# Four-layer gated cross-attention on one core: where the attention outputs are transposed and projected in PSUM

## The chip, the cores and the metric

The kernel runs on 1 core of one Trainium2 chip, in one launch. The metric is the device time of the launch in microseconds. Before the change the median of 3 runs is 848.34 us (847.66 to 849.76).

## What is computed

The reference is a stack of four gated layers on `x` of shape 16 x 128 x 128 (16 batches, 128 tokens, width 128), with a context of the same shape. Each layer is a cross-attention with 16 heads of size 8, and an MLP:

```python
x = x + jnp.tanh(g_xattn[0]) * _L0_xattn_ref(_layernorm(x), ctx_1024, ctx_1024, ...)
x = x + jnp.tanh(g_ffn[0]) * _L0_ffn_ref(_layernorm(x), ...)        # 8 experts, top 2, and a shared one
x = x + jnp.tanh(g_xattn[1]) * _L1_xattn_ref(_layernorm(x), ctx_1024, mask_BxS2_if1, ...)
x = x + jnp.tanh(g_ffn[1]) * _L1_ffn_ref(_layernorm(x), ...)        # weights of 8 bits, SiLU
x = x + jnp.tanh(g_xattn[2]) * _L2_xattn_ref(_layernorm(x), ctx_1024, ctx_1024, mask_BxSxS2_if1, ...)
x = x + jnp.tanh(g_ffn[2]) * _L2_ffn_ref(_layernorm(x), ...)        # fixed point, weights of 4 bits
x = x + jnp.tanh(g_xattn[3]) * _L3_xattn_ref(ctx_1024, _layernorm(x), mask_BxS2_bk1, ...)
x = x + jnp.tanh(g_ffn[3]) * _L3_ffn_ref(_layernorm(x), ...)        # int8 product
```

Each attention is softmax(q k^T / sqrt(8)) v over the 128 keys of the same batch, for each of 16 heads, and then a 128 x 128 output projection.

## The kernel before, in words

Every engine has its own instruction stream, written out by hand, with semaphores between them. The attention of layer L ("stage L" below) is a software pipeline. A unit is a batch b and a quarter j of the heads (4 heads, one PSUM bank of 512 columns); a stage has 64 units, and one step n of the loop for each, with 19 more steps to drain (23 in stages 2 and 3). In step n an engine does what is due for several batches at once; the lags at lines 69 and 70 say what. For batch b:

- Step 4b + j, TensorE: score products L755 (with mask products L754 in stage 2) into bank n % 2. VectorE: row maxima of them, negated, L1695 (`row_maxima`); TensorE's next score products but one wait for them.
- Step 4b + 5, TensorE: the maxima of the batch are transposed into bank 7 (L899 in stages 0 and 1, L897 in stages 2 and 3, the "near" stages). Step 4b + 6: ScalarE writes their high part (L1284 or L1279), and VectorE the low part (`low`, L146), which reads both bank 7 and the high part.
- In stages 2 and 3 the parts go as rows into the stacked queries SQ by four DMAs that GpSimd issues for each batch (L654), and everything after that is four steps later (`wait`).
- Step 4b + 8 + j, TensorE: the transposed scores, less the maxima (L826, and L828 with the maxima in stages 0 and 1) into bank 2 or 3; ScalarE: the exponential L1315 one step behind in its turn.
- From step 4b + 10, in every second step, TensorE: 16 + 16 value products L840 into bank 4 + b % 2. Step 4b + 13, ScalarE copies that bank out (L1322, semaphore `oc_cp`).
- Step 4b + 15: TensorE transposes it into bank 6 (L889), VectorE takes the reciprocals of the sums (L1785), and in step 4b + 16 the quotients ON (L1791).
- Step 4b + 18, TensorE: ON is transposed (L906) into columns 128 to 255 of bank 7. Step 4b + 19, ScalarE copies it out (L1291). Step 4b + 20, TensorE: the projection L860 into columns 256 to 383 of bank 7. Step 4b + 21, VectorE: the update of X from there (L1725, `x_done`), and one step later its statistics (L1719).

Inside a step TensorE's order is: scores, transposed scores, projection, value products, L889, transposes of maxima, L906, and then whatever projection of queries, keys or values is due. VectorE's is: low part, statistics, update, row maxima, and then the rest. ScalarE's is: high part, copy L1291, projections' sums, exponential, copy L1322.

No two engines may be at one PSUM bank at the same time, so bank 7 with its three users is guarded by semaphores:

```python
                    b = due(n, NT_LAG)
                    if b is not None:
                        pe.wait_ge(max_done, units0 + b * 4 + 4)
                        if b >= 4 + wait // 4:
                            pe.wait_ge(x_done, batches0 + b - 3 - wait // 4)
```

and at L903 and L905 the transpose of the outputs waits for the low parts of all batches whose maxima are in the bank by then (`nm_lo`), and for the update of the batch before.

SyncE issues the loads of the stacked keys and queries, SK (L440) and SQ (L390), five slots of them; a slot is loaded again when its transposed scores are done. GpSimd issues those of batches 1 and 3 (`first_stacks`), the rows of L654, and computes where it is free. SQ is zeroed by a GpSimd memset of 128 x 5120 (`zero_stacks`, L516) at the start, after stage 0 and in the MLP after stage 2; rows outside a quarter's own 32 are not written by any load. After stage 0 the memset waits for the last transposed scores (L587), and `ZEROED` counts the memsets that the loads wait for. In steps 68, 69 and 72 of stage 0 VectorE already normalises for the experts (`expert_normed`, L1650).

Of the kernel before, what the change touches and what calls it, by code (L numbers as in the profile page):

```python
# [35 lines left out]
P = 128  # L36
NB = 16
# [25 lines left out]
UNITS = NB * 4  # L63
# [5 lines left out]
NT_LAG, L_LAG = 5, 6  # L69
# [34 lines left out]
def block_turn(c, r):  # L104

    return NC + SHARED * c + r
ZEROED = (1, 2, 2, 3)

# [80 lines left out]
def flamingo(nc, a, out):  # L189
    with ExitStack() as ctx:  # L190
# [43 lines left out]
        ID = sb("ID", [P, P])  # L234
# [161 lines left out]
        def _(sp):  # L396
# [45 lines left out]
            for L in range(NL):  # L442
# [14 lines left out]
                wait_written(query_job(L, 0))  # L457
                sp.wait_ge(zeroed, ZEROED[L])
                for b in (0, 2):
# [36 lines left out]
        def _(pool):  # L496
            order = SelfOrder(pool, pool_self)

            def first_stacks(L):

                seen, job = UNITS * L, query_job(L, 0)
                if L > 0:
                    pool.wait_ge(pv_done, seen)
                for j in (job, job - 1):
                    pool.wait_ge(p_put[j % 2], 48 * (j // 2 + 1))
                pool.wait_ge(zeroed, ZEROED[L])
                for b in FIRST:
                    stack_queries(pool, L, b, first_in[b // 2])
# [77 lines left out]

            pool.wait_ge(st_done, UNITS)  # L587
            zero_stacks()
            pool.wait_ge(xb_done, NC)
# [75 lines left out]
            for i in range(5):  # L665
                pool.wait_ge(gm_part, i + 1)
                pool.partition_all_reduce(SCAL[:, 8 + i:9 + i], SCAL[:, i:i + 1], P, ABSMAX).then_inc(gm_all, 1)
                if i == 0:
                    pool.wait_ge(st_done, 3 * UNITS)
                    zero_stacks()  # L670
                if i == 1:
# [21 lines left out]
        def _(pe):  # L693
# [88 lines left out]
            def attention(L):  # L782
# [49 lines left out]
                def values(n):  # L832
# [3 lines left out]
                    if j == 0 and b >= 2:  # L836
                        pe.wait_ge(oc_cp, batches0 + b - 1)
                    for g in range(NG):
                        at = ((L % VL * NB + b) * NH + NG * g + j) * (DK + 1)
# [4 lines left out]
                for n in range(STEPS + wait):  # L844
# [13 lines left out]
                    if b is not None:  # L858
                        pe.wait_ge(ot_cp, batches0 + b + 1)
                        pe.matmul(bank[7][:, 2 * P:3 * P], OT[:, b % 2, :], WO[:, L, :], start=True, stop=True  # L860
                                  ).then_inc(y_done, 1)
# [30 lines left out]
                    if b is not None:  # L892
                        pe.wait_ge(max_done, units0 + b * 4 + 4)
                        if b >= 4 + wait // 4:
                            pe.wait_ge(x_done, batches0 + b - 3 - wait // 4)
                        if L in NEAR:
# [4 lines left out]
                    if b is not None:  # L901
                        pe.wait_ge(on_done, batches0 + b + 1)
                        pe.wait_ge(nm_lo, batches0 + min(b + 4 + wait // 4, NB))  # L903
                        if b >= 1:
                            pe.wait_ge(x_done, batches0 + b)  # L905
                        pe.transpose(bank[7][:, P:2 * P], ON[:, b % 2, :], ID[:]).then_inc(ot_done, 1)  # L906
                    c = chunk_at(OWN_V, n)
# [295 lines left out]
        def _(act):  # L1203
# [57 lines left out]
            def attention(L):  # L1261
# [9 lines left out]
                for n in range(STEPS + wait):  # L1271
# [15 lines left out]
                    if b is not None:  # L1287
                        act.wait_ge(ot_done, batches0 + b + 1)
                        if b >= 2:
                            act.wait_ge(y_done, batches0 + b - 1)  # L1290
                        act.copy(OT[:, b % 2, :], bank[7][:, P:2 * P]).then_inc(ot_cp, 1)  # L1291
                    c = chunk_at(T_STEPS[L], n - 1)
# [171 lines left out]
        def _(dve):  # L1464
# [238 lines left out]
            def attention(L):  # L1703
# [3 lines left out]
                for n in range(STEPS + wait):  # L1707
                    b = due(n, L_LAG)
                    if b is not None:
# [11 lines left out]
                    if b is not None:  # L1721
                        dve.wait_ge(y_done, batches0 + b + 1)
                        if L < 2:
                            dve.wait_ge(xb_done, NC * L + b // BC + 1)
                        dve.scalar_tensor_tensor(out=X[:, b, :], in0=bank[7][:, 2 * P:3 * P], scalar=TG[:, L:L + 1],  # L1725
                                                 in1=X[:, b, :], op0=ALU.mult, op1=ALU.add).then_inc(x_done, 1)
# [567 lines left out]
```

## Time and profile before

| | us |
|---|---|
| median of 3 runs | 848.34 |
| the profiled execution, whole | 849.29 |
| its span, first to last instruction | 847.50 |
| TensorE busy (matmul), share of the span | 676.5 (80%) |
| VectorE busy | 667.8 (79%) |
| ScalarE busy | 535.3 (63%) |
| GpSimd busy | 248.1 (29%) |

Stage 0 lies at 36 to 160 us of the span, the experts behind it up to 362, stage 1 at 362 to 480, its MLP to 516, stage 2 at 516 to 636, its MLP to 730, stage 3 at 730 to 836. In the page's names PE is TensorE (PEld its weight loads), DVE VectorE, ACT ScalarE, POOL GpSimd and SPq the queue of SyncE. In a row of waits, "A L1 <- B L2: t, k, m" says that engine A stood idle before its line L1 until engine B's line L2 was through, t us in all, in k places, m at most. In a timeline the bracket gives the idle time ahead of the instruction and what ended it; "issue" is time for which the profile shows no releaser. Busy time is an average over unlike parts, so it is read stage by stage.

### The profile page before, as it was taken

What the parts mean: (1) busy time and instruction counts of PE and PEld (TensorE: products, weight loads), DVE (VectorE), ACT (ScalarE), POOL (GpSimd) and SP (SyncE); (2) the same over time, 40 slices, a digit from 0 to 9 for tenths busy, and PEclk for the clock granted to TensorE, in tenths of its full rate; (3) what the DMA queues carried; (4) which work ended last, traced back from release to release, by engine and by line L of the source; (5) the groups of instructions that cost most, each with busy time, mean ns of one, the idle gap of its engine ahead of it and who ended that gap; (6) DMA issues with size and microseconds to landing.
All of it is one profiled execution on the core that took longest, in us unless ns stands there. A gap on an engine that the chain in (4) does not pass through costs nothing. (4 is left out here: it accounts for less than half of the span.)

```text
span 847.5 us, 22579 instructions
## 1 busy us (share of the span) xinstructions
PE 676.5 (80%) x8680; PEld 516.4 (61%) x8680; DVE 667.8 (79%) x1741; ACT 535.3 (63%) x943; POOL 248.1 (29%) x324
## 2 busy tenths in 40 slices
PE   0488899699999999969978877999979307588782
PEld 0366687467777776758867666888864106266661
DVE  5898876887788898888797386766768997778977
ACT  2355687699999999926755650666555444166670
POOL 4641186200000020012378262433412300334433
PEclk9999999999999999999999998999998758789995
DMA  6486320100000101023320102233110000223201
GB/s 244 129 252 190 97 78 3 26 2 2 2 1 2 33 14 33 2 101 85 83 77 15 26 19 57 66 87 82 29 27 1 0 0 12 64 60 73 54 4 50
DMA packets 90716, 46.21 MB, mean 55 GB/s; under 512 B 72809, under 2 KB 87570, under 8 KB 90226
## 3 DMA queue, kind: packets, MB, share of 16 engines
q1 hardware_dynamic: 83874, 38.22, 16.2%
q0 software_dynamic: 6736, 6.55, 2.8%
q8 instruction: 70, 1.15, 0.5%
q14 instruction: 36, 0.29, 0.1%
HBM read 30.80 MB, written 16.65 MB: 56 GB/s over the span
## 5 line engine op out<-in xcount | busy, mean ns | idle before, releaser
L1315 ACT ACTIVATE PR<-bank 128x512 f32<-128x512 f32 x256 | 151.4, 593 | 119.7 <-PE bank L828 63.5
L1695 DVE TENSOR_REDUCE NM<-bank 128x4 f32<-128x512 f32 x256 | 172.6, 678 | 25.3 <-PE bank L755 23.5
L826 PE MATMUL bank<-SQ,SK 128*128 128x128 f16 x1024 | 132.3, 221 | 0.2 <-ACT PR L1315 0.2
L755 PE MATMUL bank<-SK,SQ 128*128 128x128 f16 x1024 | 112.7, 225 | 23.8 <-DVE NM L1695 15.1
L146 DVE SCALAR_TENSOR_TENSOR REGION<-REGION,HS 128x512 f16<-128x512 f32 x144 | 104.5, 762 | 29.5 <-ACT REGION L1359 28.6
L1352 ACT ACTIVATE REGION<-bank,EXPERTS 128x512 f32<-128x512 f32 x144 | 108.3, 779 | 5.9 <-PE bank L698 5.0
L755 PEld LDWEIGHTS bank<-SK,SQ 128*128 128x128 f16 x1024 | 81.9, 102 | 44.9 <-DVE NM L1695 16.4
L654 POOL DMA_DIRECT2D SQ<-NMR x128 | 69.7, 546 | 129.2 <-DVE NMR L146 119.4
L696 PE MATMUL bank<-REGION 128*128 128x128 f16 x576 | 98.4, 219 | 4.4 <-DVE REGION L146 4.2
L1359 ACT ACTIVATE REGION<-REGION,EXPERTS 128x512 f16<-128x512 f32 x144 | 100.4, 727 | 0.0
L698 PE MATMUL bank<-REGION 128*128 128x128 f16 x576 | 98.3, 219 | 0.0
L697 PE MATMUL bank<-REGION 128*128 128x128 f16 x576 | 98.3, 219 | 0.0
L826 PEld LDWEIGHTS bank<-SQ,SK 128*128 128x128 f16 x1024 | 93.3, 99 | 1.7 <-issue 1.0
L840 PE MATMUL bank<-PR,VAF 128*32 128x128 f32 x2048 | 83.7, 280 | 0.8 <-ACT PR L1315 0.8
L828 PE MATMUL bank<-NHL,SELW 128*128 128x128 f16 x512 | 71.5, 220 | 0.0
L696 PEld LDWEIGHTS bank<-REGION 128*128 128x128 f16 x576 | 56.3, 98 | 11.0 <-DVE REGION L146 7.8
L572 POOL TENSOR_TENSOR X<-X,GBO 128x512 f32<-128x512 f32 x8 | 10.9, 1371 | 174.9 <-DVE REGION L1666 174.8
L697 PEld LDWEIGHTS bank<-REGION 128*128 128x128 f16 x576 | 56.4, 98 | 3.2
L840 PEld LDWEIGHTS bank<-PR,VAF 128*32 128x32 f32 x2048 | 47.8, 109 | 16.6 <-ACT PR L1315 1.8
L696 PE MATMUL bank<-XT,REGION 128*128 128x512 f16 x144 | 55.3, 384 | 1.9 <-ACT REGION L1352 1.9
L698 PEld LDWEIGHTS bank<-REGION 128*128 128x128 f16 x576 | 56.4, 98 | 0.0
L697 PE MATMUL bank<-XT,REGION 128*128 128x512 f16 x144 | 55.3, 384 | 0.0
(320 smaller groups left out, 1578.5 us busy)
## 6 DMA issues: line engine op xcount, KB each, us to landing
SK<-kscr SPq DMA_DIRECT2D x64, 128.0 KB, 2.6
SQ<-qscr SPq DMA_DIRECT2D x224, 32.0 KB, 2.3
kscr<-PJH SPq DMA_DIRECT2D x32, 128.0 KB, 2.2
qscr<-PJH SPq DMA_DIRECT2D x32, 128.0 KB, 2.1
REGION<-up_w_in SPq DMA_DIRECT2D x3, 768.0 KB, 6.5
REGION<-down_w_in SPq DMA_DIRECT2D x3, 768.0 KB, 7.0
kscr<-PJL SPq DMA_DIRECT2D x16, 128.0 KB, 2.3
qscr<-PJL SPq DMA_DIRECT2D x16, 128.0 KB, 2.2
```

What stands on the lines that cost most here:

```text
L146: return engine.scalar_tensor_tensor(out=dst, in0=src, scalar=scale, in1=hi, op0=ALU.mult, op1=ALU.subtract)
L696: pe.matmul(dst, wh, xh, start=start, stop=False)
L697: pe.matmul(dst, wh, xl, start=False, stop=False)
L698: return pe.matmul(dst, wl, xh, start=False, stop=stop)
L755: mm = pe.matmul(dst[:, cols], SQ[:, slot, j, cols], SK[:, slot, cols], start=L != 2, stop=True)
L826: mm = pe.matmul(dst[:, cols], SK[:, slot, cols], SQ[:, slot, j, cols], start=L != 2, stop=L in NEAR)
L828: mm = pe.matmul(dst[:, cols], SELW[:, NG * j + g, :], NHL[:, b % 2, :], start=False, stop=True)
L840: mm = pe.matmul(bank[4 + b % 2][32 * g:32 * (g + 1), P * j:P * (j + 1)], VAF[:, at:at + 32], PR[:, j, P * g:P * (g + 1)], start=True, sto ...
L1315: act.activation(PR[:, m % 4, :], bank[2 + m % 2][:], ACT.Exp, scale=float(DK) ** -0.5).then_inc(exp_done, 1)
L1352: act.activation(G[:, s, i, :], bank[i][:], ACT.Gelu, bias=EXPERTS[:, e, i:i + 1], scale=EXPERTS[:, e, NI:NI + 1]).then_inc(gelu_done, 1)
L1359: act.activation(GH[:, s, i - 1, :], G[:, s, i - 1, :], ACT.Identity, scale=EXPERTS[:, e, NI + 1:NI + 2]).then_inc(gh_done, 1)
L1695: ins = dve.tensor_reduce(to, bank[n % 2][:].rearrange("p (g t) -> p g t", g=NG), AX.X, ALU.max, negate=True)
```

## The change

Four edits, in the same places of all four stages. The transpose of batch b's outputs (L906), its copy (L1291), the projection (L860) and the update's operand (L1725) use bank 4 + (b + 1) % 2, the bank of the value products of batches b + 1 and b + 3, in place of bank 7. Its waits are exchanged accordingly: the transpose waits for the copy L1322 of batch b + 1, the first value products of a batch wait for the update three batches back, and the transpose of the maxima waits for the low part of the batch before. The low part on VectorE runs one step later (ScalarE's high part stays). The second and third zeroing of SQ are taken out, with their counts.

```diff
-ZEROED = (1, 2, 2, 3)
...
-                sp.wait_ge(zeroed, ZEROED[L])
+                sp.wait_ge(zeroed, 1)
...
-                pool.wait_ge(zeroed, ZEROED[L])
+                pool.wait_ge(zeroed, 1)
...
-            pool.wait_ge(st_done, UNITS)
-            zero_stacks()
             pool.wait_ge(xb_done, NC)
...
-                if i == 0:
-                    pool.wait_ge(st_done, 3 * UNITS)
-                    zero_stacks()
...
                     if j == 0 and b >= 2:
                         pe.wait_ge(oc_cp, batches0 + b - 1)
+                    if j == 0 and b >= 3:
+                        pe.wait_ge(x_done, batches0 + b - 2)
...
                         pe.wait_ge(ot_cp, batches0 + b + 1)
-                        pe.matmul(bank[7][:, 2 * P:3 * P], OT[:, b % 2, :], WO[:, L, :], start=True, stop=True
+                        pe.matmul(bank[4 + (b + 1) % 2][:, 0:P], OT[:, b % 2, :], WO[:, L, :], start=True, stop=True
...
                         pe.wait_ge(max_done, units0 + b * 4 + 4)
-                        if b >= 4 + wait // 4:
-                            pe.wait_ge(x_done, batches0 + b - 3 - wait // 4)
+                        if b >= 1:
+                            pe.wait_ge(nm_lo, batches0 + b)
...
                         pe.wait_ge(on_done, batches0 + b + 1)
-                        pe.wait_ge(nm_lo, batches0 + min(b + 4 + wait // 4, NB))
-                        if b >= 1:
-                            pe.wait_ge(x_done, batches0 + b)
-                        pe.transpose(bank[7][:, P:2 * P], ON[:, b % 2, :], ID[:]).then_inc(ot_done, 1)
+                        pe.wait_ge(oc_cp, batches0 + min(b + 2, NB))
+                        pe.transpose(bank[4 + (b + 1) % 2][:, P:2 * P], ON[:, b % 2, :], ID[:]).then_inc(ot_done, 1)
...
-                        act.copy(OT[:, b % 2, :], bank[7][:, P:2 * P]).then_inc(ot_cp, 1)
+                        act.copy(OT[:, b % 2, :], bank[4 + (b + 1) % 2][:, P:2 * P]).then_inc(ot_cp, 1)
...
-                    b = due(n, L_LAG)
+                    b = due(n, L_LAG + 1)
...
-                        dve.scalar_tensor_tensor(out=X[:, b, :], in0=bank[7][:, 2 * P:3 * P], scalar=TG[:, L:L + 1],
+                        dve.scalar_tensor_tensor(out=X[:, b, :], in0=bank[4 + (b + 1) % 2][:, 0:P], scalar=TG[:, L:L + 1],
```

## Rows read from the trace of the kernel before

**Rows 1.** Stretch, busy us of PE, PEld, DVE, ACT, POOL; clock, DMA share, GB/s.

```profile
36.00:154.00 118.00, 100.05 (x1529) 81.62 (x1528) 96.21 (x229) 75.17 (x152) 55.08 (x64) 0.99 0.44 124
352.00:470.00 118.00, 102.08 (x1607) 84.39 (x1608) 94.74 (x236) 70.67 (x141) 49.03 (x38) 0.99 0.23 65
510.00:628.00 118.00, 108.01 (x1733) 91.91 (x1733) 80.29 (x219) 61.87 (x125) 37.38 (x69) 0.98 0.23 57
740.00:836.00 96.00, 75.89 (x1150) 58.88 (x1148) 79.02 (x253) 59.67 (x123) 40.72 (x72) 0.93 0.20 47
```

**Rows 2.** Waits over the span: engine, line, what it waited for, us, times, longest.

```profile
DVE NMR L146 <- ACT NMZ L1279: 23.1, 26, 2.1
DVE NHL L146 <- ACT NHL L1284: 22.2, 27, 2.0
...
PE bank L906 <- DVE X L1725: 12.5, 8, 3.9
...
PE bank L897 <- DVE X L1725: 8.1, 9, 1.6
...
PE bank L899 <- DVE X L1725: 7.7, 9, 2.2
```

**Rows 3.** Timeline of one batch of stage 1: start, us, engine, line, idle before.

```profile
414.89 0.27 PE L899 MATMUL bank<-ID,NM 128*16 128x128 f32 x1
...
415.58 0.58 ACT L1322 COPY OC<-bank 128x512 f32<-128x512 f32 x1
...
416.34 0.28 DVE L146 SCALAR_TENSOR_TENSOR NHL<-bank,NHL 16x128 f16<-16x128 f32 x1 [1.00 <-ACT NHL L1284]
...
416.72 0.30 PE L906 MATMUL bank<-ID,ON 128*128 128x128 f32 x1 [0.32 <-issue]
...
416.86 0.67 DVE L1695 TENSOR_REDUCE NM<-bank 128x4 f32<-128x512 f32 x1
```

**Rows 4.** Timeline, end of stage 0.

```profile
147.86 1.10 DVE L1650 TENSOR_SCALAR REGION<-X,MV,RSTD 128x128 f32<-128x128 f32 x4
...
149.43 4.36 POOL L516 MEMSET SQ<- 128x5120 f32 x1 [6.02 <-PE bank L828]
...
150.34 4.15 DVE L1650 TENSOR_SCALAR REGION<-X,MV,RSTD 128x128 f32<-128x128 f32 x4
...
154.90 0.30 PE L906 MATMUL bank<-ID,ON 128*128 128x128 f32 x1 [3.86 <-DVE X L1725]
...
159.09 0.27 ACT L1291 COPY OT<-bank 128x128 f32<-128x128 f32 x1 [2.38 <-PE bank L906]
```

**Rows 5.** The same view for three stretches of stage 0.

```profile
95.00:98.00 3.00, 0.79 (x12) 0.54 (x9) 2.79 (x12) 1.07 (x2) 0.00 (x0) 1.00 0.34 77
98.20:101.60 3.40, 3.40 (x34) 2.32 (x32) 2.05 (x5) 2.21 (x5) 0.00 (x0) 0.50 0.05 10
157.00:158.00 1.00, 1.00 (x4) 0.38 (x3) 0.93 (x4) 0.00 (x0) 0.00 (x0) 0.50 0.00 0
```

**Rows 6.** Timeline, the transpose of the maxima ahead of the second of these stretches.

```profile
97.72 0.27 PE L899 MATMUL bank<-ID,NM 128*16 128x128 f32 x1 [2.21 <-DVE X L1725]
```

**Rows 7.** Waits within stages 0, 2 and 3, one row of each.

```profile
PE bank L889 <- DVE VAF L1528: 1.6, 4, 0.4
...
PE bank L906 <- issue: 1.7, 7, 0.6
...
PE bank L755 <- DMA SQ<-qscr: 2.2, 3, 0.9
```

**Rows 8.** The same view, first and second part of stage 3.

```profile
744.00:782.00 38.00, 32.89 (x511) 24.92 (x509) 29.73 (x84) 25.00 (x53) 15.22 (x28) 0.96 0.30 72
782.00:809.60 27.60, 21.52 (x360) 17.42 (x361) 25.63 (x90) 17.86 (x37) 10.88 (x20) 1.00 0.21 45
```

**Rows 9.** Timeline, the drain of stage 3.

```profile
814.89 0.27 PE L897 MATMUL bank<-ID,NM 128*32 128x128 f32 x1 [1.45 <-DVE X L1725]
```

**Rows 10.** Costliest groups of instructions, from the page.

```profile
L654 POOL DMA_DIRECT2D SQ<-NMR x128 | 69.7, 546 | 129.2 <-DVE NMR L146 119.4
```

## The prediction

> **What bounds the kernel now.** I read the views in this order: busy time by stage, waits over the whole span, then the timeline around the waits that the edit touches. In the four attention stages TensorE is busy for 100.1, 102.1 and 108.0 of 118 us and for 75.9 of 96, VectorE for 96.2, 94.7, 80.3 and 79.0 [rows 1]. The reader is to see that neither engine is full where both are heavily loaded, so the two must be waiting for each other. The list of waits shows how [rows 2]. VectorE stands 23.1 + 22.2 us waiting for ScalarE's high part of the negated maxima (L1279, L1284), ahead of the low part of L146. TensorE stands 12.5 us ahead of the transposes of the outputs (L906) and 8.1 + 7.7 us ahead of those of the maxima (L897, L899), for the residual update L1725. All of these share bank 7, so three unrelated chains are run through one another.
>
> One batch of stage 1 shows the ring [rows 3]: the maxima are transposed at 414.89, ScalarE is busy with an exponential and the 0.58 us copy L1322, VectorE idles 1.00 us until the low part at 416.34, and L906 starts 0.32 us late at 416.72 because it must wait for that low part; the row maxima that VectorE could have taken in its idle time start only at 416.86. The work of that step was ready before.
>
> **The change, part by part.** *Bank.* Output transpose, projection and update of batch b leave bank 7 for bank 4 + (b+1)%2, whose value products of batch b+1 have been copied out by then. L906 now waits for L1322 of batch b+1, one step earlier on ScalarE than the high part on which it hung; by [rows 3] that copy ends at 416.16, before the 16 products ahead of L906 are through, so I cost this wait at nothing. If that cover went, each 0.1 us would cost 1.6 us in a stage. The new wait of the value products for the update of batch b-3 is weaker than the one taken from the maxima's transposes: the same update, but awaited a step later. Queued behind it on TensorE would be 16 products, and ScalarE's copy L1322 behind them.
>
> *Low part a step later.* Same instruction, 0.28 us, but behind the row maxima of the step before instead of ahead of them; VectorE's 45.3 us of waiting can be filled. The scaled products L826/L828 wait for it in stages 0 and 1; in 2 and 3 GpSimd's four issues and their transfers stand between, with four further steps of distance. No queue is moved past another.
>
> *No zeroing.* Two memsets of 4.4 us on GpSimd go. One runs from 149.43 to 153.79, and there VectorE's four normalisations L1650 take 4.15 us against 1.10 just before [rows 4]. TensorE then idles 3.86 us until L906 at 154.90. The other, in the MLP ahead of stage 3, stands beside VectorE work that reads PSUM and is not drawn out: nothing.
>
> The terms:
> 1. End of stage 0: 4.15 - 1.10 = 3.05 us. Bounds 0 (if something else ends as late) and 3.05; VectorE is the engine on which everything waits there, so 3.05.
> 2. After that idle the granted clock is 0.50 [rows 5], 1.2 GHz instead of 2.4. About 2.5 us of expert products run so before the last L906, which ScalarE's L1291 at 159.09 awaits for 2.38 us ahead of the first Gelu. At full clock half of that goes: 1.2. Bounds 0 and 1.7.
> 3. At 97.7 L899 waits 2.21 us [rows 6], then 3.40 us run at 0.50 [rows 5]. VectorE is busy for 2.79 of 3.00 us from 95 on, so the wait itself stays in large part, as one for row maxima; but it is broken in two by other products. I take 1.8, between 0.2 (order only) and 2.21 + 1.7 = 3.9, near the middle since the clock part seems the surer half.
> 4. Stalls per batch: 1.6 us in stage 0 (L889 for the values' copy, which VectorE makes late because of its wait), 1.7 in stage 2 [rows 7], and 0.32 x 6 = 1.9 in stage 1 ([rows 3] show one of six plain or nearly plain batches). Sum 5.2; bounds 3 and 5.2.
> 5. Waits of L897 and L899 for the update: 15.8 in all, less 2.2 (term 3) and 1.45 (term 6), 12.1. They are worth only what VectorE can use. In stage 3 after 782 it is busy for 25.63 of 27.60 us [rows 8]: I take 1.0. Before 782 it has 8.3 us free and TensorE 5.1: 2.1. In stages 0 and 1, 5.5 us of such waits at some 40%: 2.2. Sum 5.3; bounds 2 and 12.1.
> 6. Drains at stage ends, where fewer products cover a wait: 1.45 us ahead of the last L897 of stage 3 [rows 9], taken at 1.2, and what L906 waits for the update there (12.5 less 3.9 of the first term, 8.6 us, mostly with VectorE full): 0.5, 0.5, 0.8 and 0.4 in the four stages. Sum 3.4; bounds 1 and 8.6.
> 7. What is late next. Where VectorE is full, a scaled product can now wait for the low part right behind the row maxima: at most 0.28 less the score products' 0.22 plus a signal, say 0.12 us, in ten batches: -1.2. In stage 3 the loads of stacked queries are already waited for, 2.2 us in three places [rows 7], and shorter batches leave them less time: -0.75. Bounds -6 and 0.
>
> Sum: 3.05 + 1.2 + 1.8 + 5.2 + 5.3 + 3.4 - 1.95 = 18.0 us. The profiled execution took 849.29 (span 847.50 and 1.79 around it), so 831.3; it stood 0.95 above the median of 848.34, so 830.3.
>
> **Two rules of the skill.** The rows show half clock after 3.86 and 2.21 us without products [rows 4 to 6], and none after 1.45 us [rows 9]. The Trainium skill (TensorE: Matmul & The Clock Gate, What's actually happening) says that the place of such a change is not tied to the kernel and varies from run to run. By that, terms 2 and most of 3 could be absent from the median before; the sum would be 15.2 in place of 18.0. One trace can't tell; the rival is below.
>
> GpSimd's issues of the maxima rows, L654, take 0.546 us on average over 128 [rows 10], so nothing holds them up now. The Trainium skill (SBUF — State Buffer, SBUF: two separate sides) says that VectorE in a two-port mode keeps GpSimd from writing descriptors until its instruction ends, which would speak against moving the low part next to other VectorE work. By that an issue would grow by at most one VectorE instruction; the sum would stay 18.0, since there are four steps of distance.
>
> **Rivals.** (a) *VectorE is the bound everywhere:* the waits of TensorE turn into waits for row maxima. For it: 25.63 of 27.60 in late stage 3. Against: the 45.3 us that it idles. Terms then 3.05, 0, 0.2, 3.5, 1.0, 1.5: 9.2 us, 839.1. Chance 0.18. (b) *The clock gives nothing back:* 18.0 - 1.2 - 1.6 = 15.2, so 833.1; 0.07. (c) *The whole chain loosens:* upper bounds of terms 3, 5 and half that of 6, no term 7: 3.05 + 1.2 + 3.9 + 5.2 + 12.1 + 5 = 30.5, so 818; 0.05. (d) *Slower:* the scaled products L826 of stages 0 and 1 wait for the moved low part. Placed behind one row maximum of 0.67 us [rows 3] plus its own 0.28, it would cost up to 0.95 x 32 = 30 us if the products came for it with no slack; less 18 that is 12 slower, 860. It decides once the low part ends after TensorE's next first score product is through; in [rows 3] the low part ends at 416.62 and two steps of products still lie ahead. 0.03. (e) *The change hardly does what it says,* because the loads of queries (the 2.2 us of [rows 7]) grow by what the batches shrink: about 847; 0.05.
>
> **Numbers.** The forecast has 0.62, and its time is 830.3. The range 823 to 840 takes in the bounds of terms 3 to 6 about the forecast and rivals (a) and (b), and leaves out (c), (d), (e), 0.13. A difference of 0.3% (2.5 us) is about what a measurement can tell: faster 0.62 + 0.18 + 0.07 + 0.05 = 0.92, same 0.05, slower 0.03.
>
> **What would show it.** VectorE's waits at L146 nearly gone, from 45 us to under 10; no wait of L897, L899 or L906 for L1725; L1650 four times in about 1.1 us at the end of stage 0, and no half clock at 98 or 156; more waits of score products for L1695. Stage 0 should shrink most (some 9 us with its end), stage 3 by 4 to 5, stage 1 by 3 to 4, stage 2 by 2 to 3; between attention stages nothing. I am wrong if the value products wait for L1725, if L826 waits for NHL, or if stage 3 keeps its length.

## The result, and the profile after

The changed kernel takes 840.40 us (median of 4 runs, 839.88 to 841.08) against 848.53 for the kernel before beside it: ratio 0.9904, 95% interval 0.9886 to 0.9921. Its profiled span is 838.3 us. It is faster, but by 8.1 us where the forecast had 18.0, and just outside the range.

Line numbers have moved by some six: L755 is now L749, L826 L820, L840 L836, L897 L893, L899 L895, L906 L900, L1322 L1316, L1650 L1644, L1695 L1689, L1725 L1719, the low part's L146 is L145, and L654 is L651.

Busy time by stage, in the columns of [rows 1]:

```profile
36.00:154.00 118.00, 102.00 (x1548) 83.23 (x1547) 98.64 (x241) 75.30 (x156) 51.08 (x63) 0.99 0.45 126
352.00:470.00 118.00, 102.41 (x1592) 84.58 (x1589) 94.42 (x236) 67.87 (x139) 49.04 (x38) 0.96 0.23 65
510.00:628.00 118.00, 107.80 (x1758) 91.54 (x1758) 84.56 (x233) 63.23 (x129) 34.76 (x64) 1.00 0.23 58
740.00:836.00 96.00, 70.27 (x1100) 53.62 (x1097) 81.96 (x272) 53.56 (x117) 38.49 (x68) 0.92 0.21 50
```

The windows are those of before, so the later ones hold other work and cannot be compared row by row. In the second one TensorE is as busy as before (102.4 against 102.1 us), but part of that is the lower clock (0.96 against 0.99). The lengths of the stages, further down, are the fair comparison. The waits over the span, beside [rows 2]:

```profile
DVE NM L1689 <- PE bank L749: 46.0, 80, 1.7
...
PE bank L749 <- DVE NM L1689: 11.2, 17, 2.0
...
PE bank L820 <- DVE NHL L145: 10.2, 10, 2.3
...
PE bank L749 <- DMA SQ<-qscr: 9.3, 6, 5.0
...
PE bank L836 <- DVE X L1719: 7.7, 8, 2.3
...
DVE NHL L145 <- ACT NHL L1278: 3.0, 2, 1.5
...
DVE NMR L145 <- ACT NMZ L1273: 1.6, 1, 1.6
```

The 45.3 us that VectorE waited for the high part are 4.6, and TensorE's three kinds of wait for the update, 28.3 us, are gone. Three have come or grown: the transposed scores wait for the low part (10.2), the value products for the update (7.7), and VectorE for scores (46.0, from 23.5). The two kinds of wait between scores and row maxima were, before:

```profile
DVE NM L1695 <- PE bank L755: 23.5, 42, 1.7
...
PE bank L755 <- DVE NM L1695: 15.1, 18, 2.0
```

One batch of stage 1, as in [rows 3]:

```profile
406.72 0.58 ACT L1316 COPY OC<-bank 128x512 f32<-128x512 f32 x1
...
408.12 0.33 PE L900 MATMUL bank<-ID,ON 128*128 128x128 f32 x1
...
409.53 0.28 DVE L145 SCALAR_TENSOR_TENSOR NHL<-bank,NHL 16x128 f16<-16x128 f32 x1
409.84 0.69 DVE L1689 TENSOR_REDUCE NM<-bank 128x4 f32<-128x512 f32 x1
```

L900 no longer waits, and the low part comes at once when its step begins. At the end of a stage, where nothing else is due, a batch takes what it should: from the first row maxima of one batch to those of the next 6.28 us became 5.69 in stage 0, 5.38 became 5.02 in stage 1, 6.14 became 5.92 in stage 2. The end of stage 0, beside [rows 4]:

```profile
145.97 0.65 PE L836 MATMUL bank<-PR,VAF 128*32 128x128 f32 x16 [1.52 <-DVE X L1719]
...
148.74 1.10 DVE L1644 TENSOR_SCALAR REGION<-X,MV,RSTD 128x128 f32<-128x128 f32 x4
...
150.23 0.30 PE L900 MATMUL bank<-ID,ON 128*128 128x128 f32 x1 [0.80 <-ACT OC L1316]
```

The drawn-out normalisations are back at 1.10 us and the idle time of 3.86 us ahead of L906 is 0.80. But this is what the new wait looks like in stage 0 (lines from 65 to 69 us) and in stage 1 (from 426 us):

```profile
65.56 1.74 DVE L1537 TENSOR_REDUCE AM<-REGION 128x3 f32<-128x1536 f32 x1
67.22 0.33 DVE L1660 TENSOR_SCALAR REGION<-X,MV,RSTD 128x128 f32<-128x128 f32 x1
67.47 0.68 DVE L1514 TENSOR_TENSOR PJL<-PJ,PJH 128x512 f16<-128x512 f32 x1
68.18 0.28 DVE L145 SCALAR_TENSOR_TENSOR NHL<-bank,NHL 16x128 f16<-16x128 f32 x1
...
68.52 0.23 PE L820 MATMUL bank<-SQ,SK 128*128 128x128 f16 x1 [1.22 <-DVE NHL L145]
...
426.61 3.14 POOL L609 TENSOR_SCALAR REGION<-REGION 128x1152 f32<-128x1152 f32 x1
...
426.84 3.21 DVE L1514 TENSOR_TENSOR PJL<-PJ,PJH 128x512 f16<-128x512 f32 x1 [0.48 <-ACT PJ L1214]
430.08 0.28 DVE L145 SCALAR_TENSOR_TENSOR NHL<-bank,NHL 16x128 f16<-16x128 f32 x1
...
430.42 0.23 PE L820 MATMUL bank<-SQ,SK 128*128 128x128 f16 x1 [2.25 <-DVE NHL L145]
```

At the head of step 4b + 7 the low part stands behind all that VectorE does in step 4b + 6, not behind the row maxima alone: in stage 0 the reductions of the experts' weights (L1537, 1.74 us, in steps 10, 14, ... 30) and in stage 1 the low part of a projection (L1514). The latter takes 0.69 us by itself and 3.21 beside GpSimd's L609. In stage 3 (744 to 810 us) the waits of TensorE are

```profile
PE bank L749 <- DMA SQ<-qscr: 4.4, 5, 1.5
PE bank L836 <- DVE X L1719: 3.9, 6, 1.6
```

where the same stretch of the kernel before had 2.2 us for the loads and this for the update:

```profile
PE bank L897 <- DVE X L1725: 6.6, 8, 1.6
```

Half clock stands in other places (clock after the length, as in [rows 5]):

```profile
162.00:166.00 4.00, 3.68 (x38) 3.68 (x39) 3.13 (x6) 3.98 (x7) 0.00 (x0) 0.57 0.00 0
431.90:435.40 3.50, 3.50 (x41) 3.08 (x41) 2.73 (x7) 1.82 (x4) 3.42 (x2) 0.51 0.30 66
```

The page's row of GpSimd's issues, beside [rows 10]; their duration is unchanged, so the low part next to other VectorE work doesn't hold them up:

```profile
L651 POOL DMA_DIRECT2D SQ<-NMR x128 | 69.6, 545 | 126.7 <-DVE NMR L145 120.7
```

Lengths of the parts, each worked out from the starts of row maxima in the trace: a stage runs from its first to its last (stage 1 from its third), "experts" includes the drain of stage 0. The last column is the time at a granted clock of half.

| profile | stage 0 | experts | stage 1 | MLP | stage 2 | MLP | stage 3 | rest | span | half |
|---|---|---|---|---|---|---|---|---|---|---|
| before | 100.6 | 229.4 | 93.3 | 55.5 | 96.0 | 117.5 | 81.3 | 35.7 | 847.5 | 100.8 |
| after | 99.0 | 225.8 | 94.4 | 55.7 | 93.7 | 116.1 | 81.1 | 34.3 | 838.3 | 95.7 |
| after, second profile | 98.1 | 225.0 | 93.7 | 55.6 | 93.7 | 116.4 | 79.6 | 33.8 | 834.2 | 87.7 |

The first 38.2 us are the same in all. The two profiles of the same kernel differ by 4.1 us and by 8.0 us at half clock, of which half is 4.0: that is how far one profile stands for the median.

### The profile page after: what moved, and what is told of

Same layout as the page of the kernel before. It is cut to its first block and busy times, and to the rows that moved or that the text cites. A ratio compares the mean times of both kernels' runs of the same rounds, so it can differ in the third digit from the quotient of the medians.

```text
span 838.3 us, 22587 instructions
## 1 busy us (share of the span) xinstructions
PE 673.7 (80%) x8680; PEld 515.6 (62%) x8680; DVE 665.9 (79%) x1741; ACT 531.1 (63%) x943; POOL 239.1 (29%) x322
## 5 line engine op out<-in xcount | busy, mean ns | idle before, releaser
L1689 DVE TENSOR_REDUCE NM<-bank 128x4 f32<-128x512 f32 x256 | 173.2, 680 | 48.6 <-PE bank L749 46.0
L820 PE MATMUL bank<-SQ,SK 128*128 128x128 f16 x1024 | 133.8, 222 | 10.7 <-DVE NHL L145 10.2
L749 PE MATMUL bank<-SK,SQ 128*128 128x128 f16 x1024 | 112.9, 225 | 22.6 <-DVE NM L1689 11.2
L145 DVE SCALAR_TENSOR_TENSOR REGION<-REGION,HS 128x512 f16<-128x512 f32 x144 | 104.5, 762 | 29.2 <-ACT REGION L1353 28.0
L749 PEld LDWEIGHTS bank<-SK,SQ 128*128 128x128 f16 x1024 | 81.3, 102 | 45.3 <-DVE NM L1689 13.6
L651 POOL DMA_DIRECT2D SQ<-NMR x128 | 69.6, 545 | 126.7 <-DVE NMR L145 120.7
L690 PE MATMUL bank<-REGION 128*128 128x128 f16 x576 | 99.9, 221 | 4.2 <-DVE REGION L145 4.0
L820 PEld LDWEIGHTS bank<-SQ,SK 128*128 128x128 f16 x1024 | 93.4, 100 | 14.6 <-DVE NHL L145 12.3
L691 PE MATMUL bank<-REGION 128*128 128x128 f16 x576 | 99.8, 221 | 0.0
L692 PE MATMUL bank<-REGION 128*128 128x128 f16 x576 | 99.8, 221 | 0.0
L836 PE MATMUL bank<-PR,VAF 128*32 128x128 f32 x2048 | 83.4, 280 | 8.4 <-DVE X L1719 7.7
L690 PEld LDWEIGHTS bank<-REGION 128*128 128x128 f16 x576 | 56.9, 99 | 10.8 <-DVE REGION L145 7.6
L836 PEld LDWEIGHTS bank<-PR,VAF 128*32 128x32 f32 x2048 | 48.1, 109 | 24.4 <-ACT PR L1309 6.9
L690 PE MATMUL bank<-XT,REGION 128*128 128x512 f16 x144 | 54.6, 379 | 1.7 <-issue 0.6
```

What stands on the lines that cost most here:

```text
L145: return engine.scalar_tensor_tensor(out=dst, in0=src, scalar=scale, in1=hi, op0=ALU.mult, op1=ALU.subtract)
L690: pe.matmul(dst, wh, xh, start=start, stop=False)
L691: pe.matmul(dst, wh, xl, start=False, stop=False)
L692: return pe.matmul(dst, wl, xh, start=False, stop=stop)
L749: mm = pe.matmul(dst[:, cols], SQ[:, slot, j, cols], SK[:, slot, cols], start=L != 2, stop=True)
L820: mm = pe.matmul(dst[:, cols], SK[:, slot, cols], SQ[:, slot, j, cols], start=L != 2, stop=L in NEAR)
```

## The experiments

Each had 5 rounds against the kernel before, and its ratio is to that. A bare interval in brackets is the 95% interval of the ratio. "Mixed" below is the variant of e6, "the low part's old step" is 4b + 6. The change was measured twice (ratios 0.9904 and 0.9928, e0), so a variant is compared with both.

**What each edit gives.**

e1_low_back: all of the change, with the low part at its old step.

```diff
-                    b = due(n, L_LAG + 1)
+                    b = due(n, L_LAG)
```

> The change, with the low part back at its old step (first thing of step 4b+6) in all stages. Theory A (the low part, put behind the jobs that VectorE does last in step 4b+6, makes the scaled products wait, 10.2 us in stages 0 and 1 and two more stretches at half clock): those waits go, VectorE waits for ScalarE's high part again (some 40 us), and the time is at or a little below the change's 840.4, 836 to 841. Theory B (moving it was what freed VectorE, and the update awaited by the value products is what holds the change back): 843 to 846, since the filled idle time is lost.

Measured: 838.24 us, ratio 0.9878 [0.9861, 0.9895]. VectorE's waits for the high part are back (22.4 and 21.0 us), the waits of L820 for the low part are gone, and it is faster than the change all the same, by 2.2 us against the change's first ratio and 4.2 against its second (e0 below). Its interval overlaps that of the change's first ratio, not of the second, so the size is rough. Giving back 43 us of VectorE's waits cost nothing.

e5_low_behind_maxima: in all stages in step 4b + 6, behind the row maxima.

```diff
-                    b = due(n, L_LAG + 1)
...
                         row_maxima(L, n)
+                    b = due(n, L_LAG)
```

> The change, with the low part in its old step 4b+6 but right behind that step's row maxima, so ahead of the step's long jobs. Theory A: keeps what the move gave (row maxima fill the wait) and takes away what it cost: no wait of the scaled products for the low part, 834 to 837, stage 0 and 1 each 2 to 4 us shorter than in the change. Theory B: as the change, 839 to 842, since the low part still comes later than before.

Measured: 837.97 us, ratio 0.9888 [0.9866, 0.9911]. No wait of L820 for the low part, stage 0 97.0 us; stage 3 83.2 us, with 11.6 us of waits for loads (9.3 in the change). The stalls went as theory A has it, but the time is above its 834 to 837, and stage 1 is shorter by 0.7 to 1.4 us only.

e3_zeroing_only: the kernel before with the second and third zeroing, and their counts, taken out.

```diff
-            pool.wait_ge(st_done, UNITS)
-            zero_stacks()
...
-                if i == 0:
-                    pool.wait_ge(st_done, 3 * UNITS)
-                    zero_stacks()
```

> The kernel before, without the second and third zeroing of the stacked queries, nothing else. Theory A (the memset after stage 0 held four normalisations for 3 us, all on the path): 848.5 less 3 to 4.5, 844 to 845.5, all of it between the last row maxima of stage 0 and the first of stage 1. Rival: the experts' start was bound elsewhere, under 1 us.

Measured: 842.60 us, ratio 0.9941 [0.9928, 0.9954], more than the 3 to 4.5 us expected. "Experts" goes from 229.4 to 225.0 us, of that 1.7 by a half-clock stretch of 3.4 us that is missing; the L1644 that took 4.15 us takes 1.10.

e4_bank_only: the moves of bank and waits, with the low part at its old step and all zeroings.

```diff
-                        pe.matmul(bank[7][:, 2 * P:3 * P], OT[:, b % 2, :], WO[:, L, :], start=True, stop=True
+                        pe.matmul(bank[4 + (b + 1) % 2][:, 0:P], OT[:, b % 2, :], WO[:, L, :], start=True, stop=True
```

> The bank move and its waits alone: low part at its old step, all three zeroings kept. Theory A: the waits of the transposes for the update go, 840 to 844; at the end of stage 0 the four normalisations still take some 4 us. Rival (the waits only change their name, to the value products for the update): 847 to 848.5.

Measured: 841.55 us, ratio 0.9935 [0.9913, 0.9957]; the normalisations at the end of stage 0 still take 4.15 us. Against 847.77 for the kernel before beside them, the medians give 5.2 us for the zeroings, 6.2 for the bank and 9.5 for both together (e1); the ratios give 5.0, 5.5 and 10.3. So the two add up within what a measurement can tell, and the low part takes 2 to 4 of that back.

**Where the low part should stand.**

e6_mixed: behind the row maxima in stages 0 and 1, at the old place in 2 and 3.

```diff
-                    b = due(n, L_LAG + 1)
-                    if b is not None:
+                    b = due(n, L_LAG)
+                    if b is not None and L in NEAR:
...
                         row_maxima(L, n)
+                    b = due(n, L_LAG)
+                    if b is not None and L not in NEAR:
```

> The change, with the low part in step 4b+6 right behind the row maxima in stages 0 and 1, and at its old place ahead of them in stages 2 and 3. Theory (the low part pays wherever it sits behind something longer than the row maxima; in stages 2 and 3 it also makes the stacked rows, and so the loads behind them, later): stages 0 and 1 keep what the variant with all four stages behind the maxima has (97.0 and 93.0 us with their half clock), stage 3 is back at 79.6, so about 3 us under that variant's 837.97: 834 to 836 us, and the waits of the score products for loads in stage 3 (apart from the first of 5 us) under 2.5 us. Rival (the place makes no difference, only the half-clock stretches moved): 837 to 839.

Measured: 835.00 us, ratio 0.9848 [0.9830, 0.9866]; once more as e6_again:

> The change with the low part behind the row maxima in stages 0 and 1 and at its old place in 2 and 3, once more, beside the other two on one chip: 834 to 836.5.

837.22 us, ratio 0.9869 [0.9849, 0.9889]. The second time is outside the 834 to 836.5 expected. L820 has no wait for the low part in either. Stage 0 is at 97.0 and 96.9 us as expected, stage 1 at 92.1 in both. Stage 3 is not back at 79.6 but at 81.5 and 81.7: this part of the theory is wrong. Two profiles of the change itself differ as much (79.6 and 81.1 us, with 7.6 and 9.3 us of waits of L749 for loads), so stage 3 says nothing about the place of the low part.

e7_magnitudes_later: the change, with the reductions L1537 one step later, so behind the low part.

```diff
-EXPERT_STEPS = [10, 14, 18, 22, 26, 30]
+EXPERT_STEPS = [11, 15, 19, 23, 27, 31]
```

> The change, with the six reductions of the experts' weights in stage 0 in steps 11, 15, ... 31 instead of 10, 14, ... 30: then none of them is the last thing that VectorE does ahead of a low part. Theory: the six stalls of L820 in stage 0 of 0.76 to 1.22 us go (those behind the projections' low parts, stage 1, stay), stage 0 shrinks by 3 to 5 us and the time from 840.4 to 836 to 838. Rival (the stalls only move, since VectorE has the same work and the same count of instructions between two low parts): L820 or L749 waits as long in stage 0, 840 to 841.

Measured: 836.80 us, ratio 0.9878 [0.9858, 0.9898], stage 0 96.8 us (6.4 of them at half clock); expected were 3 to 5 us less in stage 0, and it is 1.3 to 2.2. VectorE around one low part:

```profile
65.59 0.28 DVE L145 SCALAR_TENSOR_TENSOR NHL<-bank,NHL 16x128 f16<-16x128 f32 x1
...
66.52 1.74 DVE L1537 TENSOR_REDUCE AM<-REGION 128x3 f32<-128x1536 f32 x1
```

Of the six stalls of L820 the one at 48 us is left (0.84). The keys' and queries' projections L690 take over 3.0 us of them (1.20, 0.84 and 1.00 at 62, 82 and 89 us), so the rival had a part, but stage 0 shrinks with more half clock in it. Same work, same engine, another order.

e2_low_late_near_only: a step later in stages 2 and 3 alone.

```diff
-                    b = due(n, L_LAG + 1)
+                    b = due(n, L_LAG + wait // 4)
```

> The change, with the low part a step later in stages 2 and 3 alone, at its old place in 0 and 1. Theory: the 6 us of stalls of L820 in stages 0 and 1 go, stage 3 keeps the change's length (81.1 against 79.6 us with the old place): 838.5 to 840, between the change and the variant with the old place everywhere (838.2). Rival (late is good in stages 2 and 3, as the prediction had it, since VectorE no longer waits there): 836 to 837.5, stage 3 under 79.6.

Measured: 837.13 us, ratio 0.9871 [0.9852, 0.9891], beside e1's 0.9878: late or not makes no difference in stages 2 and 3 that can be measured (stage 2 is 93.7 us in both). The time fits the rival and the 81.3 us of stage 3 the theory; neither is confirmed. So the loss by the low part is one of stages 0 and 1.

e0_change_again: the change once more.

> The change itself, beside the other three on one chip. Both theories: 839.9 to 841.1 as first measured. If the half-clock stretches are not tied to the kernel, their places in this profile differ from those of the first one, and stage 0 or 1 differs by 1 to 2 us.

Measured: 841.80 us (835.97 to 844.56), ratio 0.9928 [0.9900, 0.9955], so above the 839.9 to 841.1 expected; its profile, the second in the table, is of the fastest of these runs. The half-clock stretches at 49.6 and 162.3 us of the first profile are missing in it.

**Is VectorE the bound?** The statistics of each batch were taken twice; the second instruction starts 0.20 us behind the first in the trace, so 64 of them are 12.8 us of VectorE, not the 18 written in the expectation.

```diff
+                        dve.bn_stats(ST6B[:, 16 * L + b, :], X[:, b, :])
                         dve.bn_stats(ST6[:, b, :], X[:, b, :]).then_inc(st6_done, 1)
```

e9_change_more_vector, and the same on the kernel before:

> The change, with the statistics of each batch taken twice in the four attention stages (a second instruction of 0.28 us per batch into a tile that nobody reads, 64 x 0.28 = 18 us of VectorE in all, 4.5 us a stage). Theory (in the changed kernel VectorE sets the end wherever it is loaded, so no waits of it are left to fill): most of it shows, 3 to 4.5 us in stages 0 and 3, 1 to 3 in stages 1 and 2, the time at 849 to 855. Rival (TensorE sets the end and VectorE still has room): 842 to 846.

> The kernel before with the same second instruction. Theory (VectorE idles 45 us ahead of the low parts, and the new instruction runs up to that wait and fills part of it): 4 to 8 us slower than before, so clearly less than what the changed kernel loses by it. Rival (VectorE was already the engine that counts before, its waits were no room): as much as the changed kernel loses, 10 us or more.

Measured: 843.84 us, ratio 0.9941 [0.9918, 0.9964], so 1 to 3 us more than the change; and 854.14 us, ratio 1.0066 [1.0044, 1.0088], 5.6 us more than before. Both theories were the wrong way round. VectorE has room in the changed kernel, by these medians more than before. Why the kernel before loses more is not shown: its profile is 6.4 us longer, and 3.6 of them are half clock (108.0 us against 100.8). The changed kernel's profile is 3.8 us longer, and its added half clock (105.2 us against 95.7) alone is worth up to 4.7. That VectorE's fullness took the gain is refuted.

e8_update_earlier: mixed, with the update at the end of step 4b + 20.

```diff
-                    b = due(n - wait, X_LAG)
+                    if n < UNITS and not (L == 1 and n < 2):
+                        row_maxima(L, n)
+                    b = due(n - wait, X_LAG - 1)
```

> The change with the low part behind the row maxima in stages 0 and 1 and at its old place in 2 and 3 (835.0 in the last session), and the residual update at the end of step 4b+20 right behind the row maxima instead of at the head of step 4b+21. Theory (the value products wait for the update because it stands behind the outputs' scaling and other work of step 4b+20): the waits of L836 for the update, 6.7 us, fall under 3, the time by 1 to 2.5 us to 832.5 to 834. Rival (VectorE is full in stage 3, so what the value products no longer wait for the score products wait for): L836 under 3 us but L749 grows by as much, 834.5 to 835.5; or slower, if VectorE now waits for the projection.

Measured: 838.14 us, ratio 0.9886 [0.9864, 0.9907], not faster than the mixed variant (0.9848, 0.9869). L836 waits 0.3 us for the update in place of 6.7, but L749 waits 2.1 us more for row maxima and L900 1.9 more for the quotients, 4.0 of the 6.4 us. Stage 0 is 1.2 us longer than in e6; its stage 3 and the MLP ahead hold 17 us more half clock, so the rest of the difference is not read from it. That is the first half of the rival, though the time is above its 834.5 to 835.5; nothing was gained.

**GpSimd beside VectorE in stage 1.** e11_no_collision is the mixed variant with two waits of GpSimd, e12_before_no_collision the kernel before with the same. In e11 and e13 the line numbers are two higher than in the change: L1516 is its L1514, L1608 its L1606, L751 its L749.

```diff
+            pool.wait_ge(p_lo, query_job(1, 3) + 1)
             order(pool.tensor_scalar(MB, MRAW, 0.0, -BIG, ALU.is_equal, ALU.mult))
...
             pool.wait_ge(l2_inv, 1)
+            pool.wait_ge(p_lo, key_job(2, 3) + 1)
```

> The change with the low part behind the row maxima in stages 0 and 1 and at its old place in 2 and 3, and two waits of GpSimd in stage 1: its mask (7.11 us from 396) starts only once the third query chunk's low part is through, and its five steps on the second layer's weights (from 420) only once the last key chunk's is. Theory (stage 1 gained nothing because VectorE's projection_lo, 0.69 us alone, takes 2.0 to 3.2 us beside these GpSimd instructions, and the stalls of TensorE of 2.27 us at 433 and 0.4 at 401 follow from that): both take 0.69 us, stage 1 shrinks by 2 to 4 us from 92.1, the time by as much, to 831 to 833. Rival (the stalls come from the 2.25 + 1.35 us of the reductions of the low half, L1605 and L1606, that follow, and stay): stage 1 within 1 us of 92.1, 834.5 to 836.

> The kernel before with the same two waits of GpSimd. Theory (the collision is older than the change, and the change only moved it so that it is 1.3 us longer and has no wait of VectorE's left to hide in): 0.5 to 2 us less than before, 846 to 847.5, less than what the waits give in the changed kernel. Rival (it costs the kernel before as much): 2 to 4 us less, 844 to 846.

Measured: 837.90 us, ratio 0.9873 [0.9854, 0.9891], and 847.38, ratio 0.9997 [0.9982, 1.0011]: nothing in either (stage 1 is even 1.4 us longer in e12). The trace of e11 shows why:

```profile
421.72 0.69 DVE L1516 TENSOR_TENSOR PJL<-PJ,PJH 128x512 f16<-128x512 f32 x1
...
426.81 2.25 DVE L1607 TENSOR_REDUCE SMALL<-REGION 128x16 f32<-128x2048 f16 x1
429.10 3.05 DVE L1608 TENSOR_SCALAR SMALL<-SMALL 128x16 f32<-128x16 f32 x1
...
432.93 0.61 PE L751 MATMUL bank<-SK,SQ 128*128 128x128 f16 x4 [3.57 <-DVE NM L1691]
```

L1516 is at 0.69 us, but a 16-column L1608 now takes 3.05 (1.35 in e6, and 0.17 where no long GpSimd work stands beside it, e15), and stage 1 keeps its 92.1 us. The collision had only moved. e13_gpsimd_after_rows and e14_change_gpsimd_after_rows (on the change) put it behind those as well:

```diff
-            pool.wait_ge(p_lo, key_job(2, 3) + 1)
+            pool.wait_ge(max_done, UNITS + 48)
```

> As the mixed variant with two waits of GpSimd, but the second one is for the row maxima of step 47 of stage 1, so that the five steps on the second layer's weights come behind both the last key chunk's low part and the kept-rows reductions (L1605, L1606). Theory (the collision was only moved from projection_lo, 3.2 to 0.69 us, to the 16-column L1606, 1.35 to 3.05 us, and the stall of 2.27 us became 3.57): now no VectorE instruction of stage 1 is drawn out, the stall at 433 falls to 1.5 to 2 us (the 2.25 us reduction stays), stage 1 goes from 92.1 to 89 to 90.5 us. Rival (something else of VectorE's is drawn out by the same GpSimd work further on, or the GpSimd work that follows becomes late): 92 or more, or the MLP behind it grows.

> The change itself (low part at the head of step 4b+7) with the same two waits of GpSimd. Theory: the stalls of L820 of 1.7 us at 401 and 2.25 us at 428 to 430, behind the drawn-out projection_lo, fall to under 0.5 us each, stage 1 from 93.7 to 94.4 us goes to 90 to 92, the time from 840.4 to 837 to 839. Rival: stage 1 keeps its length, 840 to 842.

Measured: 844.60 us, ratio 0.9951 [0.9933, 0.9969], and 847.14, ratio 0.9985 [0.9973, 0.9997]; stage 1 takes 99.2 and 100.0 us. Both are slower than what they were built on, and e14 is above both of its ranges. The rival of e13, in the extreme (GpSimd, then the other two engines):

```profile
432.23 3.14 POOL L611 TENSOR_SCALAR REGION<-REGION 128x1152 f32<-128x1152 f32 x1
435.45 4.13 POOL L612 TENSOR_SCALAR REGION<-REGION 128x1152 f32<-128x1152 f32 x1
439.66 3.16 POOL L613 TENSOR_SCALAR REGION<-REGION 128x1152 f32<-128x1152 f32 x1
```

```profile
433.42 1.97 DVE L1592 TENSOR_SCALAR SMALL<-MV 128x8 f32<-128x8 f32 x1
435.42 0.17 DVE L1593 TENSOR_SCALAR SMALL<-MV 128x8 f32<-128x8 f32 x1
435.63 3.97 DVE L1572 TENSOR_SCALAR R<-SMALL 128x16 int32<-128x16 int32 x1
...
446.50 0.61 PE L751 MATMUL bank<-SK,SQ 128*128 128x128 f16 x4 [10.62 <-DVE NM L1691]
```

The reader is to see the ends: L1592 is through at 435.39 and L1572 at 439.60, just ahead of GpSimd's next instruction at 435.45 and 439.66. Four of these VectorE instructions of 8 or 16 columns (the others are L1574 and L1577, 2.76 and 1.99 us) waited for the end of the GpSimd instruction that was under way.

e15_change_gpsimd_out and e16_before_gpsimd_out leave that work out, so the second layer's weights stay unquantised, and keep the mask behind L1514 (in e16, where the code is that of before, behind L1520):

```diff
+            pool.wait_ge(p_lo, query_job(1, 3) + 1)
...
-            order(pool.tensor_tensor(w, w, inv, ALU.mult))
...
-            pool.tensor_tensor(w, w, scale, ALU.mult).then_inc(l2_deq, 1)
+            pool.tensor_tensor(w[:, 0:1], w[:, 0:1], scale[:, 0:1], ALU.mult).then_inc(l2_deq, 1)
```

> The change itself without the five GpSimd steps on the second layer's weights (only the last of them on 32 columns is left, so those weights are wrong), and the mask of GpSimd behind the third query chunk's low part: no long GpSimd instruction stands beside a two-input VectorE instruction in stage 1 any more. Theory (the collisions took stage 1's gain): stage 1 goes from 93.7 to 94.4 us (two runs) to 89 to 91, the stalls of L820 at 401 and 430 from 1.7 and 2.25 us to under 0.7, the time from 840.4 to 835 to 838. Rival (they took none of it): stage 1 within 1 us of 93.7, 839 to 841.

> The kernel before with the same left out. Theory: it loses less by the collisions than the changed kernel, since part of them falls into VectorE's waits: stage 1 from 93.3 to 91.5 to 92.5 us, 846 to 847.5; the change then gives 2 to 3 us in stage 1 where it gives none with them. Rival (the collisions cost both the same, and the change gives nothing in stage 1 for another reason): stage 1 as much shorter as in the changed kernel without them, 89 to 90.5.

Measured: 834.76 us, ratio 0.9840 [0.9821, 0.9859], and 844.48, ratio 0.9963 [0.9945, 0.9980]. Leaving the work out takes away whatever else it costs too, not the collisions alone. Stage 1 is 89.2 us (6.8 at half clock) in the change and 91.2 (none) in the kernel before. Without collisions the change gives 2.0 us in stage 1; with them it gives 93.3 - 94.4 = -1.1, and -0.4 in the second profile. The collisions cost the changed kernel 4.4 to 5.1 us there and the kernel before 2.1. Half clock has a part in this: with half of it taken off on both sides the change gives 5.4 us without collisions and 2.3 and 1.3 with them (3.4 us of half clock in the stage before, 10.2 and 6.8 after). The difference by the collisions, 2.4 to 4.1 us, stands in either reckoning. The theory of e15 held for stage 1. In e16 stage 1 fell by a little more than expected, and the whole time, 844.48 us, is below the 846 to 847.5, since other parts became shorter too (the MLP behind stage 1 by 1.9 us, of which 1.7 is half clock).

## Why the prediction was right and where it failed

**Right.** *Term 1* (end of stage 0, 3.05 us): L1644 took 1.10 and "experts" without its half-clock share shrank by 2.7 us (e3). Stage 2 shrank by 2.3 us, as forecast (2 to 3), but that was luck in part: 1.7 of them are a half-clock stretch of 3.4 us that is missing after. *Term 4* (stalls per batch): 0.59, 0.36 and 0.22 us a batch in the plain batches of stages 0, 1 and 2 against 0.40, 0.32 and 0.24 written; but few batches are plain. The cost of L900's new wait, nothing in mid-stage, held; at stage ends it is 0.8. The rule on GpSimd's issues rightly changed no number.

**Wrong: term 7, the step that failed.** Without it the time is inside the range (e6, 835.0 and 837.2 us). It let the scaled products wait "for the low part right behind the row maxima: at most 0.28 less the score products' 0.22 plus a signal, say 0.12 us, in ten batches". There are ten waits indeed, but of 10.2 us, since the low part stands behind everything of the step before. The text had taken step 4b + 6 of a plain batch for all of them; the lists of what is due in which step (lines 75 to 87) were in the code. Rival (d) named the place, and put its price on row maxima too. Not all of the 10.2 are lost: the new place costs 2 to 4 us against the old one (e1), and 3 to 7 against the best one (e6, two ratios each). The forecast also counted on VectorE's waits as room to be filled; with 43 of them back (e1) the kernel was no slower.

**Wrong: term 5 and the drains of term 6, mis-sized.** Together with terms 3 and 4 they are the larger part of the miss (see the sum below). They priced 12.1 us of waits for the update at 5.3, and the drains at 3.4. In stage 3 between 744 and 810 us the update costs 3.9 in place of 6.6, now ahead of the value products, and the loads 4.4 in place of 2.2 (about 2.6 in the second profile, so that part is no fixed loss). Its whole gain in length is 0.2 and 1.7 us in the two profiles against 4 to 5 forecast. The drain's 1.45 us [rows 9] came back as 1.63 ahead of L836. The same engine, behind in the same work, is waited for at another line; e8 removed that line's waits and got others.

**Wrong: stage 1, 3 to 4 us.** Part of the gain is there (2.0 us, e15 against e16) and is taken by GpSimd's collisions, which grew because VectorE reached L1514 at another moment of GpSimd's work: 2.77 us before, 3.21 after, and 2.3 in place of 1.44 at the earlier one. The prediction had priced this kind of collision at the end of stage 0 and did not look for it elsewhere.

**Terms 2 and 3, the clock.** Under half clock at 156 us [rows 5] lay a true cause, the 3.86 us. It stands in four profiles (before, e10, e12, e16), each time with a stretch at 154 to 156, and neither stands in any other. But 11 of the 15 profiles without the memset have a stretch at 160 to 165, beside a wait of 2.33 to 2.40 us of L690 for L145 that all 15 have; "experts" differs by 0.8 us between the two profiles of the change, of which one has it. The wait of 2.21 us at 97.7 [rows 6] stayed, at L690 (2.27 at 99.4). A wait of 2.0 to 2.3 us stands there in all 20 profiles, and the half clock behind it came and went: of the five kernels with the old bank (before, e3, e10, e12, e16) only the first shows it, of the 15 others three do. So term 2 came in part and term 3 not at all. The places vary from run to run, as the Trainium skill says (TensorE: Matmul & The Clock Gate, What's actually happening). The 15.2 that the prediction gave for that case was the better sum, though the change's own stretches vary as much.

**Rival (a)** gave 839.1 us, near the measured time, and its reason is wrong: with 12.8 us more VectorE work the change loses 1 to 3 us (e9). A number that fits proves no mechanism.

**The signs.** All three of the prediction's signs of being wrong came: L836 waits for the update (7.7 us), L820 for the low part (10.2 us), and stage 3 keeps its length in the first profile. Of the signs for it, VectorE's waits at the low part fell from 45 to 4.6 us and no transpose waits for the update, but the score products wait less for row maxima (11.2 us against 15.1), not more. Stage 0 with its end was to shrink by some 9 us; stage 0 and "experts" together shrank by 5.2 and 6.9 us in the two profiles. (The bound of rival (c) takes 5 us for half of term 6's 8.6, a slip of 0.7 that changes no chance.)

**The sum** again, with what the runs gave: zeroing 5.0 to 5.2 (e3) where terms 1 and 2 had 4.25, zeroing and bank together 9.5 to 10.3 (e1), low part -2 to -4; 8.1 and, measured again, 6.3 us in all. Terms 3 to 6 had 15.7 us for the bank and the low part. With the low part in its best place (e6, 11 to 13 us in all) 6 to 8 of these came, so 8 to 10 us are missing in these terms, and the place of the low part took 3 to 7 more where term 7 had 1.2. What each of the terms 3 to 6 gave by itself was not separated.

## What to carry to other kernels

Before an instruction is moved "one step later", write down for every step that it lands behind what else its engine does there, from the schedule and not from a plain iteration: its new price is set by the longest of these, and the first consumer decides whether it counts. A wait removed from a line can come back at the next line that needs the same late engine: here 28.3 us of waits for the update went, 7.7 came back, and the move of the bank gave 5.5 to 6.2 us in all (e4). And look for every place where a VectorE instruction meets long GpSimd work, since an edit elsewhere shifts these meetings; moving GpSimd's work behind one victim can hand it to the next (e11), and a chain of tiny instructions was the worst of them here (e13).

## What the runs showed of the hardware

VectorE instructions on 8 or 16 columns of SBUF took 0.17 us alone and up to 3.97 beside GpSimd, ending within 0.3 us of the end of GpSimd's instruction each time in e13; a difference of two tiles of 512 columns (L1514) took 0.69 alone and up to 3.21. Row maxima that read PSUM stayed at 0.6 to 0.7 us (e13), and the reduction of 2048 SBUF columns at 2.25 (e6, e11), beside the same GpSimd work. The Trainium skill has this as an exclusive lock on a shared port pair (SBUF — State Buffer, Who interferes with whom); these traces agree.

Two statistics instructions in a row start 0.20 us apart though each shows 0.28 (e9): a doubled instruction took up VectorE for its distance from start to start. And the same kernel's runs spread over 8.6 us (835.97 to 844.56) in one set of five rounds, as much as the change gives.
